# A third batch prepared ahead, the first batch turned on TensorE, and last stores that run on into attention

**Profile.** The page is one execution under the profiler, slowest core; times in us unless marked ns, Lnnn a source line. Parts: engine busy times, 40 slices in busy tenths (PEclk is TensorE's granted clock), DMA queues, the critical chain, the costliest instruction groups (busy, mean ns, idle before and its releaser), DMA issues. The chain is left out here.

```text
span 3453.9 us, 61039 instructions
## 1 busy us (share of the span) xinstructions
PE 3259.7 (94%) x22602; PEld 1162.5 (34%) x22602; DVE 3006.9 (87%) x4477; ACT 2705.0 (78%) x5326; POOL 1069.3 (31%) x1020
## 2 busy tenths in 40 slices
PE   6997799999999999999999999999999999998997
PEld 4654222323222323232323232323232323224654
DVE  6865889999999999999999999999999998995865
ACT  5841488888888888888888888888888888886840
POOL 2440133333333333333232323232323232122410
PEclk8998799999999999999999999999999999999998
DMA  4337121313131313131313121312131222213336
GB/s 133 98 138 285 49 69 33 81 33 81 33 81 33 81 33 82 33 81 35 79 36 78 39 76 40 77 39 76 39 76 43 72 43 61 57 41 96 98 124 268
DMA packets 184779, 263.32 MB, mean 76 GB/s; under 512 B 96340, under 2 KB 137108, under 8 KB 170148
## 3 DMA queue, kind: packets, MB, share of 16 engines
q1 hardware_dynamic: 177700, 256.28, 26.7%
q10 hardware_dynamic: 6784, 3.15, 0.4%
HBM read 121.91 MB, written 51.38 MB: 50 GB/s over the span
## 5 line engine op out<-in xcount | busy, mean ns | idle before, releaser
L1674 DVE TENSOR_REDUCE attn_part_max<-attn_ps 128x2 f32<-128x1024 f32 x2048 | 2442.4, 1220 | 207.5 <-PE attn_ps L1803 172.9
L1921 ACT ACTIVATE attn_probs<-attn_ps 128x512 f32<-128x512 f32 x4096 | 2161.1, 598 | 365.5 <-PE attn_ps L1816 365.4
L1816 PE MATMUL attn_ps<-attn_q_rows,attn_k_rows 50*128 50x512 f16 x4096 | 1258.8, 384 | 43.0 <-ACT attn_probs L1921 25.2
L1803 PE MATMUL attn_ps<-attn_k_rows,attn_q_rows 48*128 48x512 f16 x4096 | 1129.3, 386 | 19.9 <-DVE attn_part_max L1674 19.1
L1830 PE MATMUL attn_ps<-attn_probs,attn_v_ones 128*32 128x512 f32 x8192 | 1092.7, 605 | 0.7 <-ACT attn_probs L1921 0.7
L1816 PEld LDWEIGHTS attn_ps<-attn_q_rows,attn_k_rows 50*128 50x128 f16 x4096 | 308.0, 94 | 1327.1 <-ACT attn_probs L1921 1212.5
L1566 POOL CAST attn_max_parts<-attn_max_whole 16x128 f16<-16x128 f32 x128 | 36.0, 281 | 1161.3 <-ACT attn_max_whole L1869 1161.2
L1803 PEld LDWEIGHTS attn_ps<-attn_k_rows,attn_q_rows 48*128 48x128 f16 x4096 | 224.0, 94 | 160.9 <-DVE attn_part_max L1674 140.4
L1830 PEld LDWEIGHTS attn_ps<-attn_probs,attn_v_ones 128*32 128x32 f32 x8192 | 161.2, 108 | 246.5 <-issue 153.2
L1765 PE MATMUL attn_ps<-attn_shared,attn_w_qk 128*128 128x256 f16 x1536 | 211.8, 275 | 19.8 <-PEq L26 19.8
L1611 POOL TENSOR_TENSOR attn_alpha_t<-attn_alpha_t 128x256 f32<-128x256 f32 x120 | 88.0, 733 | 294.3 <-ACT attn_alpha_t L1898 258.4
(11 more groups left out here) (200 smaller groups left out, 2548.9 us busy)
## 6 DMA issues: line engine op xcount, KB each, us to landing
attn_q_rows<-attn_alpha_t SPq DMA_DIRECT2D x384, 64.0 KB, 2.2
attn_k_rows<-attn_alpha_t SPq DMA_DIRECT2D x384, 64.0 KB, 2.3
ffn_x_back<-in_L_attn_x SPq DMA_DIRECT2D x16, 1024.0 KB, 13.1
after_first_ffn<-ffn_x_back SPq DMA_DIRECT2D x16, 1024.0 KB, 13.0
attn_slot_out<-attn_alpha_t SPq DMA_DIRECT2D x256, 64.0 KB, 2.4
attn_alpha_t<-inverse_denominators SPq DMA_DIRECT2D x32, 512.0 KB
attn_alpha_t<-after_first_ffn SPq DMA_DIRECT2D x16, 1024.0 KB, 9.9
after_attention<-attn_alpha_t SPq DMA_DIRECT2D x16, 1024.0 KB, 4.3
```

Of the source, the lines that this page charges most:

```text
L1674: dve.tensor_reduce(part_max[:, G % 2, j, :, t, half], pair, AX.X, ALU.max).then_inc(dve_emptied, 1)
L1803: last = pe.matmul(ps[:, bank + e, :], q_rows[rows_e, G % NG, j, t * P:(t + 1) * P], k_rows[rows_e, G % NG, j, half * HALF:(half + 1) * HA ...
L1816: pe.matmul(ps[:, bank, :], k_rows[rows_e, G % NG, h // 2, kt * P:(kt + 1) * P], q_rows[rows_e, G % NG, h // 2, half * HALF:(half + 1) * H ...
L1921: act.activation(probs[:, quad % NQ, h, :], bank_of(s, b0), ACT.Exp, scale=1.0 / (SCALE * SCALE)).then_inc(act_emptied, 1)
```

**Timings so far.**

| | value |
|---|---|
| median of three runs | 3456.27 us |
| the profiled execution's own time | 3455.7 us |
| its span | 3453.9 us |
| PE (TensorE) busy | 3259.7 us, 94% |
| DVE (VectorE) busy | 3006.9 us, 87% |
| ACT (ScalarE) busy | 2705.0 us, 78% |
| POOL (GpSimd) busy | 1069.3 us, 31% |
| mean granted clock of TensorE | 0.98 |

**Reference program.**

```python
x = x + 0.5 * ffn(layernorm(x))
x = x + attn(layernorm(x))
x = x + 0.5 * ffn(layernorm(x))

def ffn(x):                                    # 64 slots a batch
    h = gelu(concat(x, slot_mean) @ w1 + b1)
    logits = (h @ w2 + b2) / (abs(tau) + 0.1)
    alpha = softmax over the top 8 slots of logits, 0 elsewhere
    si = (alpha.T @ x) / (alpha.sum(tokens) + 1e-8)
    S_new = gru(si, S)                         # 1024 slots in all
    y = S_new + softmax(q k.T * scale) @ v     # between the slots of a batch
    return (alpha @ (layernorm(y) @ wvp + bvp)) @ wo + bo

def attn(x):                                   # 16 heads of 16 channels
    q, k, v = split(x @ W_qkv + b_qkv)
    return (softmax(q k.T) / sqrt(256) @ v) @ W_out + b_out
```

**Change tried.**

- Batch 0 of attention is turned by TensorE, behind residual tile 27 of 32 in the first feed-forward; ScalarE takes the high halves out of PSUM and VectorE the low ones, behind its last addition. The two transposing DMAs and GpSimd's splitting of that batch go.
- The end of the first feed-forward no longer waits for the stores of pairs 5, 6 and 7. Attention waits for them after its opening: SyncE before the first row of maxima, ScalarE before the first exponential, GpSimd before it sets one half of the ones beside the values, which VectorE set whole before. Tiles of attention are put in another order in memory, so that those that are written early lie off the buffers still being stored.
- A third batch of the second feed-forward is loaded and normalised in attention's tail; it has a buffer of its own, which a tile of the slot work shares.
- In the second feed-forward's opening, attention's last division moves behind GpSimd's shift and power of the first step, and attention's last projection and its additions move about one step later.
- Semaphores are merged (one for three loads, one for three steps of the last division, five in place of eight for the residual loads).

The diff, cut to its core:

```diff
     shared = sb("shared", [P, 3, TT * (D + 1)])
-    c.x_first = [shared[:, i].rearrange("p (t d) -> p t d", t=TT) for i in range(2)]
+    c.third = sb("third", [P, TT * (D + 1)])
+    c.x_first = [rows.rearrange("p (t d) -> p t d", t=TT) for rows in (shared[:, 0], shared[:, 1], c.third[:, :])]
     flat = [shared[:, i, 0:TT * D] for i in range(3)]
...
-        AHEAD, TURNED = (2, 1) if ending else (0, 0)
+        AHEAD, TURNED = (3, 1) if ending else (0, 0)
         with ExitStack() as own:
-            x_ring = sb("x_ring", [P, R - 2, TT, D + 1], F32, own)
-            x_slots = c.x_first + [x_ring[:, r] for r in range(R - 2)]
+            x_ring = sb("x_ring", [P, R - 3, TT, D + 1], F32, own)
+            x_slots = c.x_first + [x_ring[:, r] for r in range(R - 3)]
             stats = sb("stats", [P, TT, 6], F32, own)
...
                     pool.wait_ge(c.last_packed, 64)
-                    pool.tensor_tensor(c.inv_wide, c.o_packed[:, KT - 1, :], c.inv_wide, ALU.mult).then_inc(c.last_divided, 1)
-                    pool.wait_ge(c.last_divided, 1)
-                    pool.tensor_copy(c.ctx_parts[:, 0, KT - 1, :], c.inv_wide).then_inc(c.last_ctx_high, 1)
-                    pool.wait_ge(c.last_ctx_high, 1)
-                    pool.tensor_tensor(c.ctx_parts[:, 1, KT - 1, :], c.inv_wide, c.ctx_parts[:, 0, KT - 1, :], ALU.subtract).then_inc(c.last_ctx, 1)
+                    pool.tensor_tensor(c.inv_wide, c.o_packed[:, KT - 1, :], c.inv_wide, ALU.mult).then_inc(c.last_ctx_step, 1)
+                    pool.wait_ge(c.last_ctx_step, 1)
+                    pool.tensor_copy(c.ctx_parts[:, 0, KT - 1, :], c.inv_wide).then_inc(c.last_ctx_step, 1)
+                    pool.wait_ge(c.last_ctx_step, 2)
+                    pool.tensor_tensor(c.ctx_parts[:, 1, KT - 1, :], c.inv_wide, c.ctx_parts[:, 0, KT - 1, :], ALU.subtract).then_inc(c.last_ctx_step, 1)
...
                     rsqrt(b)
-                if ending:
-                    divide_last()
                 for n in range(B):
...
                         rsqrt(n + 3)
+                    if ending and n == 0:
+                        divide_last()
                     scale(n)
...
                 for n in range(STEPS):
+                    if ending and 2 <= n < 4:
+                        add_last(2 * n - 4, 2 * n - 3)
                     if n < B:
                         find_top(n)
-                    if n + 2 < B:
+                    if AHEAD <= n + 2 < B:
                         normalise(n + 2)
...
                         weigh(n)
-                    if ending and 1 <= n < 3:
-                        add_last(2 * n - 2, 2 * n - 1)
                     if n % 2 == 0 and 4 <= n <= B + 2:
...
                         turn_rows(n + 1, (0, 1))
+                    if ending and n == 2:
+                        project_last(0, 1)
                     if n < B:
...
                         turn_rows(n + 1, (2, 3))
-                    if ending and 1 <= n < 3:
-                        project_last(2 * n - 2, 2 * n - 1)
+                    if ending and n == 2:
+                        project_last(2, 3)
                     if n % 2 and 5 <= n <= B + 3:
...
                         take_rows(n + 1, (0, 1))
-                    if n % 2 == 0 and n + 2 < B:
+                    if n % 2 == 0 and AHEAD <= n + 2 < B:
                         normalise(n + 2)
...
             b_out_loaded = sem("b_out_loaded")
-            x_in_place = [sem(f"x_back_in{p}") for p in range(PAIRS)]
-            stored = [sem(f"stored{p}") for p in range(PAIRS)]
+            x_in_place = [sem(f"x_back_in{p}") for p in range(RP)]
+            late = c.LATE if attn_weights is not None else ()
+            stored = [c.late_stored[p] if p in late else sem(f"stored{p}") for p in range(PAIRS)]
             mixed, added = sem("mixed"), sem("added")
...
                     last.then_inc(c.fold_ready, 1)
+                def first_turn():
+                    pe.wait_ge(c.xn_ready, 1)
+                    pe.wait_ge(out_taken[1], QP // 2)
+                    for n in range(TT // 2):
+                        for t in (2 * n, 2 * n + 1):
+                            for k in range(KT):
+                                last = pe.transpose(ps[:, 4 + n, (t % 2 * KT + k) * P:(t % 2 * KT + k + 1) * P], c.x_ln[:, t, k * P:(k + 1) * P], c.ident[:, :])
+                        last.then_inc(c.first_turned, 1)
...
                 out(1)
-                back(*range(10, PAIRS * TILES))
-                if attn_weights is not None:
+                if attn_weights is None:
+                    back(*range(10, PAIRS * TILES))
+                else:
+                    back(*range(10, 28))
+                    first_turn()
+                    back(*range(28, PAIRS * TILES))
+                    pe.wait_ge(c.first_low, TT // 2)
                     fold_bias()
...
                                              ALU.mult, ALU.add).then_inc(c.b_o_ready, 1)
+                def first_low():
+                    for n in range(TT // 2):
+                        dve.wait_ge(c.first_high, n + 1)
+                        high = c.xn_parts[:, 0, 2 * n:2 * n + 2].rearrange("p t k n -> p (t k n)")
+                        dve.tensor_tensor(c.xn_parts[:, 1, 2 * n:2 * n + 2].rearrange("p t k n -> p (t k n)"), ps[:, 4 + n, :], high,
+                                          ALU.subtract).then_inc(c.first_low, 1)
...
                     last.then_inc(c.xn_ready, 1)
-                    act.wait_ge(c.xn_ready, 1)
+                def first_high():
                     act.wait_ge(y_ready[1], QP)
-                    act.activation(c.x_parts[:, 0], c.x_ln, ACT.Identity).then_inc(c.xn_high, 1)
-                def first_turn():
-                    for part, made in ((0, c.xn_high), (1, c.xn_low)):
-                        act.wait_ge(made, 1)
-                        act.dma_start_transpose(c.xn_parts[:, part].rearrange("p t k n -> p (t k) n"),
-                                                c.x_parts[:, part].rearrange("p t d -> p (t d)")).then_inc(c.xn_turned, 16)
-                    act.wait_ge(c.xn_turned, 32)
+                    for n in range(TT // 2):
+                        act.wait_ge(c.first_turned, n + 1)
+                        act.activation(c.xn_parts[:, 0, 2 * n:2 * n + 2].rearrange("p t k n -> p (t k n)"), ps[:, 4 + n, :],
+                                       ACT.Identity).then_inc(c.first_high, 1)
...
                     first_normalise()
-                    first_turn()
+                    first_high()
...
         xn_high, xn_low, xn_turned = c.xn_high, c.xn_low, c.xn_turned
-        qk = sb("qk", [P, 2, T])
+        probs = sb("probs", [P, NQ, GH, HALF])
+        v_odd = sb("v_odd", [P, NG, TT, GH, 2 * DH])
+        v_even = sb("v_even", [P, NG, TT, GH, 2 * DH])
+        v_ones = v_even, v_odd
         q_rows = sb("q_rows", [P, NG, NJ, T], F16)
         k_rows = sb("k_rows", [P, NG, NJ, T], F16)
-        v_ones = sb("v_ones", [P, 2, NG, TT, GH, 2 * DH])
-        probs = sb("probs", [P, NQ, GH, HALF])
+        qk = sb("qk", [P, 2, T])
         part_max = sb("part_max", [P, 2, NJ, NE, TT, CHUNKS])
...
-                sp.wait_ge(xn_low, n)
+                if n > 1:
+                    sp.wait_ge(xn_low, n - 1)
                 sp.dma_start(x_ln[:, :, :], rows(x_in, n, n)).then_inc(x_loaded, 16)
...
                 for part, made in ((0, xn_high), (1, xn_low)):
-                    sp.wait_ge(made, n + 1)
+                    sp.wait_ge(made, n)
                     sp.dma_start_transpose(xn_parts[:, part].rearrange("p t k n -> p (t k) n"),
...
-                sp.wait_ge(xn_turned, 16 * 2 * (B))
-                sp.wait_ge(stored, 16 * 2)
-                for i in range(2):
-                    sp.dma_start(c.x_first[i][:, :, 0:D], rows(x_out, i, i)).then_inc(c.ahead_loaded[i], 16)
+                sp.wait_ge(xn_turned, 16 * 2 * (B - 1))
+                sp.wait_ge(stored, 16 * 3)
+                for i in range(3):
+                    sp.dma_start(c.x_first[i][:, :, 0:D], rows(x_out, i, i)).then_inc(c.ahead_loaded, 16)
...
             load_x(1)
+            for p in c.LATE:
+                sp.wait_ge(c.late_stored[p], 32)
             max_rows(0)
...
             split(0, 0, PREP - 1)
+            pool.wait_ge(c.late_stored[7], 32)
+            pool.memset(v_odd[:, :, :, :, :], 1.0).then_inc(v_odd_filled, 1)
             split_max(0)
...
-            dve.memset(v_ones[:, :, :, :, :, :], 1.0).then_inc(v_filled, 1)
+            dve.memset(v_even[:, :, :, :, :], 1.0).then_inc(v_filled, 1)
             for kind, n in opening:
...
             ahead_normalise(0)
+            ahead_statistics(2)
             ahead_normalise(1)
+            ahead_normalise(2)
             ahead_t = c.xn_t.rearrange("p k t -> p (k t)")
...
                     act.wait_ge(v_filled, 1)
+                elif n < 2 * TT:
+                    act.wait_ge(v_odd_filled, 1)
                 if n // TT >= 2:
```

(46 more changed lines are left out.)

5 lines of the change are left out of this document (1 added, 4 removed).

**After the run.** Run time went down by 0.7%.

The changed kernel takes 3433.12 us (median of four runs, 3430.9 to 3439.87) against 3456.33 us before: 23.2 us less, a ratio of 0.993 (95% interval 0.9918 to 0.9942). The profiled execution took 3431.27 us with a span of 3429.5 us.

A forecast was written before the change was run, and what follows sets the result against it. It took chains of waiting, not any engine, as the limit at the two seams around attention: 3456.3 - 10 - 9 = 3437, plus 1 us for the moved last projection, gives 3438 us, 8 times in 10 between 3430 and 3446.

The forecast's parts named there:

- first seam: Between the first feed-forward's last residual addition and attention's first matmul: removing the DMA waits was to gain 10 us.
- two DMA chains: End of the first feed-forward: batch 0's transposing DMAs (24.9 us) and the last stores beside them fill the gap.
- a seam that it itself put at 1.59: From compute's end near 336.5 us to attention's start near 339.5 to 340; a bare seam costs TensorE 1.59 us.
- the four subtractions: Behind the last residual addition: four added subtractions of 512 columns, estimated at 2.8 us.
- the bias fold and its taking: End of the first feed-forward, behind the last residual addition: estimated at 1.5 us.
- the hold-up by the transposes: End of the first feed-forward: sixteen transposes hold the two-bank exchange up by some 1.5 us.
- the time go to the other side: Late stores delay row copies, first seam gains nothing, added work delays both seams some 4 us: 3460 us; slower: 0.02.
- Second seam: Before the second feed-forward's second-batch hidden layer, where TensorE idles 7.99 us: 9 us gained by the third batch.
- the third batch's wait: Second feed-forward's opening: ScalarE sits 6.86 us in the third batch's normalisation; preparing it in attention's tail removes the wait.
- the final division in front of GpSimd's first shift: Second feed-forward's opening: the division no longer stands before the first top-8 shift; no size of its own.
- the moved projection: Attention's last projection, moved in the second feed-forward's opening: gives 1 us back.
- The lead is kept: After the second seam: VectorE is 98% busy, so the lead lasts to the end; no size of its own.

**Why the prediction was right.**

The forecast was 3438 us, a gain of 10 us at the first seam and 9 at the second, less 1. The kernel gained 23.2 us and, measured again, 21.5; both lie within the range, on the faster side of its middle.

**First seam, the mechanism.** The forecast said that the first feed-forward's end was held by two DMA chains, the transposes of batch 0 and the last stores, and that both had to go. This is shown. With the transposes put back alone, attention's first matmul came at 349.80 us, as before the change (350.12), and the kernel took 3446.64 us. With only the wait for the last stores put back it came at 345.78 and the kernel took 3442.23 us, and with neither at 336.44 (3433.12 us). Counted from the start of batch 0's statistics, turning on TensorE alone is worth 4.1 us, the late stores alone 0.1 us, and both together 12.6 us. The sixteen transposes on TensorE take 1.97 us, and ScalarE and VectorE take the result out of PSUM in 2.06 and 2.47 us, where the two DMAs span 24.9. That span holds more than the transposes' own work: the first sat 19.8 us in its issue beside the stores, and a transpose of the same size lands in 4.0 us (median of 30) inside attention. So the two chains were likely not independent. The forecast did not ask what made the span long and did not need to, since TensorE's way avoids the queues. The Trainium skill, "DMA: Bandwidth & Descriptors", "Alternative transpose paths", lists TensorE's way from SBUF to PSUM as useful when the data is already on the chip; the trace agrees, with 1.97 us against 24.9 beside the stores.

**First seam, the size.** Here a term was mis-sized. The forecast had the stage's compute end near 336.5 us and attention start near 339.5 to 340, some 3 us for a seam that it itself put at 1.59; with 1.59 its own sum gives 338.1 us and a gain of 12. Compute ended at 335.64 in an execution that was 1.1 us ahead at batch 0's statistics, so its end was forecast to 0.3 us, but not its parts: the four subtractions took 2.5 us (forecast 2.8), the bias fold and its taking 2.5 (1.5), and the hold-up by the transposes was 1.1 (1.5). The first matmul followed 0.8 us later. The seam was therefore worth 12.6 us of that stretch, not 10. In the medians the first seam alone is worth 10.6 us. Where the other 2 us went is open: attention itself, from its first matmul to the second feed-forward's, took 2785.6 us in place of 2784.6, but over all eight traces it goes from 2784.1 to 2786.4, so this 1 us shows nothing.

**The late stores' side effects.** The forecast had them landed before the first row copies. They were: the queues moved 41 GB/s from 342 to 343 us and nothing in the next microsecond, and the first row copy was issued at 343.31. So the way in which the forecast saw the time go to the other side, stores that hold the row copies back, did not open in the traces taken.

**Second seam, the mechanism.** The forecast named two things, the third batch's wait and the final division in front of GpSimd's first shift, and gave most of the gain to the first. The wait was as described: with only two batches ahead ScalarE waited 6.83 us for the shift and TensorE 7.96 us, and the kernel took 3443.97 us. But the step that gave the 9 us to the third batch was wrong. With three batches ahead and the division first, GpSimd waited 16.66 us for the inverses of attention's sums, which come by DMA, with the first shift behind it, and the kernel took 3448.64 us, against 3446.64 us with the whole second seam undone: the preparation alone brought nothing. The new order alone took 3443.97 us, which is not told apart from 3446.64 by its interval. Both together took 3435.79 us beside the same 3446.64. The sum came out because both parts were in the change.

**Second seam, the size.** The forecast of 9 less 1 was low: in the medians the second seam was worth 10.4 us alone and 10.9 on top of the first. It reckoned with idle time and had no term for TensorE's clock. With the 8 us idle stretch gone the granted clock stayed at 1.00 from 3122 to 3186 us. Before, TensorE idled 7.99 and then 3.12 us, and the clock was 0.51 from 3162 to 3169, where 24 matmuls took 4.27 us in place of 2.78, and the second batch's hidden layer took 5.25 us in place of 3.70. How much of the 10.9 us that makes is not known, and part of it is chance: the first batch's hidden layer also took 5.40 us in place of 3.70, but 3.70 too with the whole second seam undone, and the changed kernel measured again had a slow stretch of its own (24 matmuls in 4.87 us). The 1 us set against the moved projection was not measured by itself. What the change does give back is another thing: the division runs one step later, delays the second shift to 3145.44 us, and makes VectorE's normalisation take 4.70 us.

**The lead is kept.** At the fifth batch's logits the changed kernel was 24.9 us ahead and at its end 24.4 us. The extra work in attention's tail cost nothing visible: attention took 2785.6 us with it and 2786.4 us with two batches. Halving the memset of the ones brought nothing either: 16.5 us from attention's first matmul to its first maximum before, 16.6 us after.

The main cause of the measured outcome, 21.5 to 23.2 us, is that at each seam two waits that hang on a DMA went together: the transposes and the last stores at the first, the third batch's load and the inverses in front of GpSimd's first shift at the second. At the first seam the turning on TensorE alone shortened the stretch by 4.1 us, the late stores alone by 0.1, both by 12.6. At the second neither half alone is clear of noise, and both are worth 10.9 us in the medians. Undoing one half left 3442 and 3447 us at the first seam and 3444 and 3449 us at the second, against 3433 to 3436 us with all four.

**What to carry to other kernels.**

At a seam where everything waits, list all chains that end there with their end times before costing a change: the gain of cutting one is its distance to the next one (here 0.1 and 4.1 us alone, 12.6 together), and a change that looks worthless alone may be the missing half of one that pays. Ask also whether the chains lengthen each other: the transposes took 24.9 us beside the stores, and one lands in 4.0 us elsewhere in this kernel. On an engine that works in order, whatever waits for a DMA belongs behind the work that others wait for, however short the work behind it is. Time the end of a stage from the last thing that it waits for, and add the seam's own cost from a row, once.

**What the runs showed of the hardware.**

VectorE was held up beside GpSimd's division. VectorE's four normalising operations took 1.37 us together when GpSimd was idle (the third batch, where only two were prepared ahead) and 4.70 us beside the division, from 0.405 to 2.281 us each. In the changed kernel they moved on at 3142.30 us, as GpSimd's second division step had ended at 3142.2, and the last of them began at 3144.5, as the third step had ended at 3144.4. The Trainium skill, "SBUF — State Buffer", "Who interferes with whom", says that such an operation, in a mode that uses the port pair shared with GpSimd, and a GpSimd instruction exclude each other: whichever is issued first has the pair for its whole length, and the other is blocked. The trace agrees, with 4.70 against 1.37 us. That the operations ran in that mode is not shown here.

A seam between two stages costs little when compute ends it and more when a DMA does: 0.8 us from VectorE's last operation to the next stage's first matmul, and some 3 us from the last bytes of the stores to it when the stage waited for them.

Two transposing DMAs issued beside the bulk stores were slow to get through: the first sat 19.8 us in its issue, and the pair landed 25.2 and 7.1 us after their issues. The 30 that attention issues land after 4.0 us (median).

TensorE's granted clock differs between executions of equal work, and with it the time, by some us. The same first feed-forward reached batch 0's statistics at 309.36 us in one trace of the changed kernel, at 310.87 in another, and at 313.78 in the run with the second seam undone. The clock between 20 and 40 us was 0.64, 0.51 and 0.61, and between 40 and 60 us 1.00, 1.00 and 0.83. It does not explain the whole spread of the changed kernel's executions, from 3430.9 to 3439.87 us: the slowest of them had the highest mean granted clock of its four (0.985, the others 0.983 to 0.984). No trace of that one exists, and what held it, a late store perhaps, stays open.
